# Work up to the first scan of a two-layer kernel reordered: late layernorm earlier, B, C and dt's low rank part in one product

## What was changed

In the late layernorm's path, GpSimd normalises its two late chunks ahead of the skip matrices (with factor and offset in place of subtract and multiply), and TensorE transposes the late half ahead of the last early block of the input projection. The warm-up is 24 products in place of 32. For the early half dt's low rank part, B and C come from one product by tokens (160 columns); ScalarE takes both out of PSUM, TensorE transposes the low rank part, and ScalarE copies it again. The late half's low rank part is computed by rows as before, but ahead of most of the early half's dt projection and into a buffer of its own, so that dt's projections of both halves follow each other. ScalarE's and TensorE's orders are set to match, and a silu table load stands one instruction earlier.

```diff
--- before.py
+++ after.py
@@ -148,7 +148,8 @@
         c_sb = xn[0:NS, 0:HC, :].rearrange("p c d -> p (c d)")
         dtr = xn[:, HC:HC + 2, :].rearrange("p c d -> p (c d)")
         sign0 = xn[:, HC + 2:TC, :]
-        u_late = [u[:, 0, :], u[:, 1, :], sign0.rearrange("p c d -> p (c d)"), dtr]
+        lr_sb = sign0.rearrange("p c d -> p (c d)")
+        u_late = [u[:, 0, :], u[:, 1, :], dtr, lr_sb]
 
         with ExitStack() as before:
             wcol0 = sbt(before, "wcol0", [P, KC, 2 * D])
@@ -333,10 +334,10 @@
             "hist_added": "Pool: that part of a block of the late half",
             "conv_done": "DVE: the other taps",
             "hc_ready": "Act: silu of the convolution",
-            "x_mm": "PE: dt's low rank part of a half",
-            "dtr_ready": "Act: the same in SBUF",
+            "x_mm": "PE: dt's low rank part: early half's transposed, late half's",
+            "dtr_ready": "Act: dt's low rank part: early half's by tokens, by rows, late half's by rows",
             "dt_mm": "PE: a block of half of dt's projection",
-            "bc_mm": "PE: B and C by tokens of a half, then C by rows",
+            "bc_mm": "PE: B and C by tokens of a half (the early one with dt's low rank part), then C by rows",
             "bc_out": "Act: the same in SBUF",
             "dt_ready": "Act: softplus of a block of a half",
             "skip_ready": "Pool: the skip weights as diagonal matrices, then B of the second step",
@@ -570,7 +571,7 @@
                 last.then_inc(s["ln_T"], 1)
 
             pe.wait_ge(s["constants_set"], 4)
-            keep_warm(32, 0)
+            keep_warm(24, 0)
             pe.wait_ge(s["c_silu"], 1)
             pe.wait_ge(s["ld_mod0"], 16)
             for n in range(2 * KC):
@@ -596,17 +597,35 @@
             pe.wait_ge(s["ld_win"], 16)
             pe.wait_ge(s["ln_h"], 1)
             pe.wait_ge(s["ln_h1"], 1)
-            for j in range(EC):
+            for j in range(EC - 1):
                 in_proj(0, j, 4 + j)
             ln_transpose(0, 0, 1)
+            in_proj(0, EC - 1, 4 + EC - 1)
 
 
             def half(th):
                 return slice(th * HT, (th + 1) * HT)
 
 
-            def low_rank(th, j, b):
-                return mm(ps[:, b, :], wx[:, j, 0:R0], hc[:, j, half(th)], start=j == 0, stop=j == EC - 1)
+            def late_low_rank(j, b):
+                pe.wait_ge(s["hc_ready"], EC + j + 1)
+                return mm(ps[:, b, :], wx[:, j, 0:R0], hc[:, j, half(1)], start=j == 0, stop=j == EC - 1)
+
+
+            def early_x_proj(j):
+                pe.wait_ge(s["hc_ready"], max(j + 1, 2))
+                for c in range(HC):
+                    at = c % 2 * (R0 + 2 * NS)
+                    last = mm(ps[:, 4 + c // 2, at:at + R0 + 2 * NS], hc[:, j, c * P:(c + 1) * P], wx[:, j, :],
+                              start=j == 0 and c % 2 == 0, stop=j == EC - 1 and c % 2 == 1)
+                return last
+
+
+            def low_rank_transpose(b):
+                pe.wait_ge(s["dtr_ready"], 1)
+                for c in range(HC):
+                    last = nc.tensor.transpose(ps[:, b, c * P:(c + 1) * P], lr_sb[:, c * P:(c + 1) * P], ident[:])
+                last.then_inc(s["x_mm"], 1)
 
 
             def bc_by_tokens(th, j, b):
@@ -625,11 +644,11 @@
 
 
             def dt_proj(th, j):
-                if th == 0 and j == EC - 1:
+                if th == 0 and j == 0:
                     pe.wait_ge(s["bc_out"], 1)
                 if th and j == EC - 1:
                     pe.wait_ge(s["dt_ready"], EC + 1)
-                mm(ps[:, DT_BANKS[th][j], :], wdt[:, j * P:(j + 1) * P], dtr, start=True, stop=True).then_inc(s["dt_mm"], 1)
+                mm(ps[:, DT_BANKS[th][j], :], wdt[:, j * P:(j + 1) * P], lr_sb if th else dtr, start=True, stop=True).then_inc(s["dt_mm"], 1)
 
 
             def u_transpose(src, b):
@@ -643,20 +662,23 @@
                     pe.wait_ge(s["ln_h"], 1 + KC)
                 in_proj(1, j, j)
 
+            late_in_proj(0)
+            late_in_proj(1)
             pe.wait_ge(s["ld_mix"], 32)
-            pe.wait_ge(s["hc_ready"], 1)
-            low_rank(0, 0, 4)
-            for j in range(EC):
-                late_in_proj(j)
+            early_x_proj(0)
+            early_x_proj(1)
+            late_in_proj(2)
+            late_in_proj(3)
+            early_x_proj(2)
+            early_x_proj(3).then_inc(s["bc_mm"], 1)
+            late_low_rank(0, 0)
+            late_low_rank(1, 0)
+            low_rank_transpose(6)
+            late_low_rank(2, 0)
+            pe.wait_ge(s["dtr_ready"], 2)
+            dt_proj(0, 0)
+            late_low_rank(3, 0).then_inc(s["x_mm"], 1)
             for j in range(1, EC):
-                pe.wait_ge(s["hc_ready"], j + 1)
-                last = low_rank(0, j, 4)
-            last.then_inc(s["x_mm"], 1)
-            for j in range(EC):
-                last = bc_by_tokens(0, j, 5)
-            last.then_inc(s["bc_mm"], 1)
-            pe.wait_ge(s["dtr_ready"], 1)
-            for j in range(EC):
                 dt_proj(0, j)
 
 
@@ -666,15 +688,12 @@
                     pe.wait_ge(s["uT_sb"], 2)
                 u_transpose(u[:, j % 2, :], U_BANKS[j])
 
-            pe.wait_ge(s["hc_ready"], NH * EC)
-            for j in range(EC):
-                last = low_rank(1, j, 0)
-            last.then_inc(s["x_mm"], 1)
             early_u(0)
-            c_transpose(0, 1)
-            pe.wait_ge(s["dtr_ready"], 2)
+            pe.wait_ge(s["dtr_ready"], 3)
             for j in range(EC):
                 dt_proj(1, j)
+                if j == 0:
+                    c_transpose(0, 1)
                 if j == 1:
                     early_u(1)
 
@@ -1235,8 +1254,8 @@
             ln_root(0, 1)
             late_norm(0)
             last_tap(0, 1)
+            nc.scalar.preload_act_table_set("silu_and_others")
             last_tap(0, 2)
-            nc.scalar.preload_act_table_set("silu_and_others")
             conv_silu(0, 0)
             modulate(0, 1, 0, 0, 1, 0)
             last_tap(0, 3)
@@ -1245,17 +1264,26 @@
             conv_silu(0, 2)
             last_tap(1, 1)
             conv_silu(0, 3)
+            conv_silu(1, 0)
             last_tap(1, 2)
-            conv_silu(1, 0)
             last_tap(1, 3)
             conv_silu(1, 1)
 
 
-            def low_rank_out(th, b):
-                act.wait_ge(s["x_mm"], th + 1)
-                if th:
-                    act.wait_ge(s["dt_mm"], EC)
+            def early_x_out():
+                act.wait_ge(s["bc_mm"], 1)
+                parts = ps[:, 4:6, 0:2 * (R0 + 2 * NS)].rearrange("p b (c n) -> p b c n", c=2)
+                A(lr_sb.rearrange("p (b c r) -> p b c r", b=2, c=2), parts[:, :, :, 0:R0], ACT.Copy).then_inc(s["dtr_ready"], 1)
+                A(bct[:, 0:HC, :].rearrange("p (b c) n -> p b c n", c=2), parts[:, :, :, R0:], ACT.Copy)\
+                    .then_inc(s["bc_out"], 1)
+
+            def early_low_rank_out(b):
+                act.wait_ge(s["x_mm"], 1)
                 A(dtr, ps[:, b, :], ACT.Copy).then_inc(s["dtr_ready"], 1)
+
+            def late_low_rank_out(b):
+                act.wait_ge(s["x_mm"], 2)
+                A(lr_sb, ps[:, b, :], ACT.Copy).then_inc(s["dtr_ready"], 1)
 
             def bc_out(th, b):
                 act.wait_ge(s["bc_mm"], 2 * th + 1)
@@ -1271,16 +1299,18 @@
                 z, bias = ps[:, DT_BANKS[th][j], :], small0[:, j, 5:6]
                 A(dt_[:, j, half(th)], z, ACT.Softplus, bias=bias).then_inc(s["dt_ready"], 1)
 
-            low_rank_out(0, 4)
+            early_x_out()
             conv_silu(1, 2)
+            early_low_rank_out(6)
             conv_silu(1, 3)
-            bc_out(0, 5)
             nc.scalar.preload_act_table_set("softplus")
-            for j in range(EC):
+            softplus(0, 0)
+            late_low_rank_out(0)
+            for j in range(1, EC):
                 softplus(0, j)
-            low_rank_out(1, 0)
+            softplus(1, 0)
             c_out(0, 1)
-            for j in range(EC):
+            for j in range(1, EC):
                 softplus(1, j)
             nc.scalar.preload_act_table_set("exp_and_others")
 
@@ -1492,15 +1522,15 @@
             pool.wait_ge(s["constants_set"], 4)
             pool.wait_ge(s["c_silu"], 1)
             nc.gpsimd.tensor_copy(scb[:], over(scs[:].unsqueeze(3), [P, 2, KC, P])).then_inc(s["constants_set"], 1)
+            pool.wait_ge(s["ln_scale"], 2)
+            for c in range(HC + HC // 2, TC):
+                ts(xn[:, c, :], x[:, c, :], rs[:, c:c + 1], nmr[:, c:c + 1], ALU.mult, ALU.add)\
+                    .then_inc(s["constants_set"], 1)
+
             pool.wait_ge(s["ld_ident"], 16)
             pool.wait_ge(s["ld_small"], 16)
             tt(skip[:], over(ident[:].unsqueeze(1), [P, EC, P]), over(small0[:, :, 6:7], [P, EC, P]), ALU.mult)\
                 .then_inc(s["skip_ready"], 1)
-
-            pool.wait_ge(s["ln_scale"], 2)
-            for c in range(HC + HC // 2, TC):
```

(4 more changed lines are left out.)

## What the kernel has to compute

```python
h = layernorm(x) * (1 + ca) + sa                      # (1024, 256)
h, gate = split(h @ in_proj_w.T)                      # 512 channels each
h = silu(causal_conv(h, conv_w, K=4) + conv_b)
dt, B, C = split(h @ x_proj_w.T, [128, 128 + 16])     # 128 + 16 + 16 columns
dt = softplus(dt @ dt_proj_w.T + dt_proj_b)           # 512 channels
dA = exp(dt[..., None] * A); dBu = (dt * h)[..., None] * B
s_t = s_(t-1) * dA_t + dBu_t                          # scan over tokens, 16 states a channel
y = sum_n s_t * C_t + h * D; y = y * silu(gate); out = y @ out_proj_w.T
```

## Where the time went without the edit

| | us |
|---|---|
| median of 3 runs | 365.42 (365.07 to 365.45) |
| span of the profiled execution, slowest core | 347.1 (cores 343.9 to 347.1) |
| PE busy | 319.3 (92%) |
| DVE busy | 264.6 (76%) |
| ACT busy | 242.7 (70%) |
| POOL busy | 178.7 (52%) |

### One profiled run, no edit

One profiled execution on the slowest core, in us unless ns is written; L12 is line 12 of the kernel. 1 busy time (PEld: TensorE's weight loads), 2 busy tenths in 40 slices (PEclk: granted clock), 3 DMA queues, 4 the chain that ended last, 5 costly groups with the idle time before them and its releaser, 6 DMA issues.

```text
span 347.1 us, 5913 instructions; the slowest of 8 cores (343.9 to 347.1 us)
## 1 busy us (share of the span) xinstructions
PE 319.3 (92%) x2257; PEld 258.5 (74%) x2257; DVE 264.6 (76%) x430; ACT 242.7 (70%) x399; POOL 178.7 (52%) x95
## 2 busy tenths in 40 slices
PE   8999998989988998979889999989897999998995
PEld 3544658978877786769778899878775977685884
DVE  1589428988999989999988899995379666614675
ACT  3686649899999899997998699944425584134311
POOL 1131101999999988989999999821000001000142
PEclk9999899999999999999999999999999999999899
DMA  7910004021212331380162221001799400000000
GB/s 181 324 64 1 0 6 122 32 60 30 62 34 59 60 58 40 52 238 16 30 179 51 51 54 32 0 2 28 236 321 341 191 0 2 1 0 0 2 2 18
DMA packets 10828, 25.87 MB, mean 75 GB/s; under 512 B 2576, under 2 KB 3216, under 8 KB 10032
## 3 DMA queue, kind: packets, MB, share of 16 engines
q1 hardware_dynamic: 10512, 25.46, 26.2%
q10 hardware_dynamic: 288, 0.03, 0.1%
HBM read 25.29 MB, written 0.20 MB: 73 GB/s over the span
## 4 chain that ended last, share of the span: by engine, by line
PE 53%; POOL 20%; ACT 12%; DVE 7%; issue 6%; POOLq 0%; DVEq 0%; ACTq 0%
POOL st_ring L1559 17%; PE ps L721 4%; PE ps L701 4%; PE ps L751 4%; PE ps L538 4%; ACT dA_ring L1295 4%; ACT sw L1306 4%; PE ps L586 4%; PE ps L1093 3%; PE ps L912 3%; PE ps L632 3%; PE ps L699 2%; PE ps L1063 2%; PE ps L543 2%; PE ps L609 2%
## 5 line engine op out<-in xcount | busy, mean ns | idle before, releaser
L1559 POOL TENSOR_TENSOR st_ring<-st_ring,cbc 128x2048 f32<-128x2048 f32 x31 | 141.2, 4569 | 4.9 <-DVE st_ring L1758 3.4
L1306 ACT ACTIVATE sw<-uT,bct 128x512 f32<-128x512 f32 x120 | 85.3, 711 | 9.8 <-PE ps L701 8.0
L1295 ACT ACTIVATE dA_ring<-dt_,aneg 128x512 f32<-128x512 f32 x128 | 90.1, 709 | 0.0
L1758 DVE TENSOR_TENSOR_SCAN st_ring<-dA_ring,carry,ps 128x512 f32<-128x512 f32 x64 | 78.2, 1268 | 6.1 <-ACT dA_ring L1295 2.7
L1758 DVE TENSOR_TENSOR_SCAN st_ring<-dA_ring,ps 128x512 f32<-128x512 f32 x64 | 74.4, 1205 | 5.6 <-ACT dA_ring L1295 2.9
L701 PE MATMUL ps<-ident,sw 128*128 128x128 f32 x480 | 73.2, 275 | 5.8 <-DVE st_ring L1758 3.2
L721 PE MATMUL ps<-ident,st_ring 128*128 128x128 f32 x480 | 70.7, 274 | 2.6 <-POOL st_ring L1559 2.6
L701 PEld LDWEIGHTS ps<-ident,sw 128*128 128x128 f32 x480 | 55.2, 142 | 10.8 <-DVE st_ring L1758 6.5
L721 PEld LDWEIGHTS ps<-ident,st_ring 128*128 128x128 f32 x480 | 56.7, 143 | 8.2 <-issue 4.5
L1597 POOL TENSOR_TENSOR g<-hT,g 128x512 f16<-128x512 f32 (+1 forms) x6 | 6.7, 1118 | 44.7 <-DVE g L2107 44.7
L1588 POOL TENSOR_TENSOR ks<-kk,wkt 128x512 f32<-128x512 f32 x1 | 1.6, 1567 | 47.4 <-ACT wkt L1437 47.4
(11 more groups left out here) (342 smaller groups left out, 503.8 us busy)
## 6 DMA issues: line engine op xcount, KB each, us to landing
cbc<-c_rows SPq DMA_DIRECT2D x31, 256.0 KB, 3.5
w<-in_w_dram SPq DMA_DIRECT2D x3, 1600.0 KB, 22.4
x<-in_x_dram SPq DMA_DIRECT2D x2, 512.0 KB, 7.4
wmix<-in_win_dram SPq DMA_DIRECT2D x2, 512.0 KB, 9.6
wg<-in_wg_dram SPq DMA_DIRECT2D x1, 1024.0 KB, 9.3
wu<-in_wu_dram SPq DMA_DIRECT2D x1, 1024.0 KB, 12.2
wd<-in_wd_dram SPq DMA_DIRECT2D x1, 1024.0 KB, 15.4
dt_<-in_wcol_dram SPq DMA_DIRECT2D x1, 768.0 KB, 8.5
```

What stands on the lines that cost most here:

```text
L1295: A(dA_ring[:, i % (2 * EC), :], dt_[:, j, half(th)], ACT.Exp, scale=aneg[:, n, j:j + 1])\
L1306: ins = A(sw[:, k % 2, c, :], uT[:, th * HC + c, :], ACT.Copy, scale=bct[:, th * HC + c, n:n + 1])
L1559: tt(states, states, over(cbc[:, k % RING, :].unsqueeze(1), [P, EC, HT]), ALU.mult).then_inc(s["cmul_done"], 1)
L1758: V.tensor_tensor_scan(st_ring[:, r, j, :], dA_ring[:, i % (2 * EC), :], ps[:, 4 + i % 3, :], first, ALU.mult, ALU.add).then_inc(s["scan_d ...
```

## Timing with the edit

Faster: a run takes 4.3% less time than it did.

| | before | after |
|---|---|---|
| median, 7 runs each | 365.21 us (363.66 to 390.28) | 350.73 us (347.78 to 363.51) |
| slowest core's span in the profiled execution | 347.1 us | 346.0 us |
| median span of a die's cores, profiled execution | 345.3 and 346.0 us | 344.7 and 343.3 us |

The ratio is 0.957 with a 95% interval of 0.949 to 0.965: faster, and by nearly three times the 5.1 us of the forecast. But the spans of the two profiled executions differ by 1.1 us only. In some executions of either kernel two, four or six cores are held at a granted TensorE clock of 0.81 from about 20 to 181 us, which lengthens their spans by some 15 us; all 7 executions behind the 365.21 us lie where the times of such executions lie, and 4 of the 7 behind the 350.73 us had no such core. The ratio above sets the one kind against the other.

A forecast was written before the change was run, and what follows sets the result against it. The prediction took the path ahead of the first scan, mainly TensorE's, as the bound: -1.7 (start), -0.3 (table load) and -3.1 us (stretch from 31.8 us) sum to -5.1 us, giving 360.3 us, range 358.8 to 362.8 us.

The forecast's parts named there:

- the 5.1 us of the forecast: Ahead of the first scan: summed gain -1.7 - 0.3 - 3.1 us, putting that scan near 49 us and the time at 360.3 us.
- the base: Whole kernel: the starting time from which the forecast took its 5.1 us to reach 360.3 us.
- the warm-up's 1.7 us: Kernel start: eight fewer warm-up products at about 0.21 us each bring the shift and scale columns forward 1.7 us.
- the strongest rival named in the forecast: Input projections: clock falls to half after fewer warm-ups and 0.9 us waiting; about +5 us, 367 us; slower given 0.07.
- The reordered stretch: Ahead of the first scan: joint product 4.3 us for 6.9, transposes +0.45, lost filler +0.86, table load moved -0.3.
- The clock behind the narrow products: Early dt products: clock 0.50 after 3.5 us of 32-column products; 5.21 us should become 3.43, saving 1.8 us.
- should reach the end whole: From the first scan on: the 31 later steps are unchanged, so the scan's forward shift carries fully to the end.

## Looking back

### Why the measured time is 14 us lower, and the forecast of 5 was wrong in size

**Main cause of the measured difference.** In part of the executions two, four or six cores are held at a granted clock of 0.81 between 20 and 181 us, with either kernel, and the time is then 12 us (after) to 15 us (before) longer. For the kernel before, 35 further executions have the clock of every core on record: 10 without such a core took 349 to 355 us, 25 with one 363.5 us and more. All seven executions first timed of the kernel before, whose clocks are not on record, lie in the upper range by their times (363.66 us and more); of the kernel after four of the seven had no held core. With the clocks of every core recorded on the same chip, the kernel before took 365.45 us and the kernel after 361.47 us, and one in seven of after's executions was free of held cores, as one in seven and one in eleven of before's. The change itself is worth 4.0 us, 1.1%, where cores are held (3.2 us against a second set of seven of the kernel before), and about 1 us where none is (349.3 us, median of 5, against 350.3, median of 10 on two chips; the two sets overlap). That the rest, some 10 us, is the mix of executions is shown; what decides when cores are held is not. The count of warm-up products gives no order: with 16, 2 of 13 executions were free of it, with 24, 8 of 22, and with 32, 16 of 63 (seven of these told by their times alone). With 32 it was 2 of 26 on one chip and 14 of 30 on another. Whether the change has a part in the share is open as well: 5 of 14 executions of the kernel after were free of held cores, 10 of 42 of the kernel before. The Trainium skill, page "TensorE: Matmul & The Clock Gate", section "Seeing it yourself", tells of a peak-current limit that takes a whole die to 13/16 of the clock once a third core of it runs dense products. 13/16 is the 0.81 of the traced windows, but here pairs of cores were taken and the others of the same die often left at 0.99, and the measurement decides. Whether it is that limit no run here shows.

**The step of the forecast that failed first: the base.** It took a trace in which no core was held, with a slowest span of 347.1 us, and subtracted its sum from a time of 365.42 us, as if the 18.3 us between them were fixed. In executions recorded with both, time and slowest span lie about 2 us apart (347.78 and 346.0; 363.49 and 361.7). The gap of 18.3 us said that the timed executions were of another kind than the traced one. Where cores are held the kernel after takes 361.5 us, near the 360.3 us that was forecast, but by luck: the warm-up's 1.7 us did not come, 1.0 us of the shift was lost near the end, and held cores gained more than the others.

**Warm-up, forecast -1.7 us, measured none.** Eight fewer warm-up products were to bring the start forward by their own 1.7 us, because the weights were taken to have landed 2 us before. That was read from one core of the trace before, where they landed at 8.95 us and the warm-up ended at 11.41. On its other seven cores they landed 0.8 us before the end of the warm-up at most, and on four of them after it. Over the eight cores the columns began at 10.85 us (9.77 to 11.41) with 32 products and at 10.16 us with 24, then waiting for the transfer (1.61 us on one core). GpSimd's part of the late layernorm, which was to come 1.7 us earlier too, began at 18.6 us before and 18.5 us after in the mean. The gap had a price: the clock fell to 0.50 around the first input projection on several cores, and the way from there to the first scan rose from 35.64 us, which it is with 32 products on every undisturbed core, to 36.18 us in the mean. With the 32 products put back the kernel after had its undisturbed cores (mean clock 0.975 or more) at 342.7 us instead of 344.1; in the traces most of that lies near the end, where fewer clock falls came, and not at the start. The gain from an earlier start and the loss behind it cancel: the kernel before with only the 24 products had undisturbed cores at 345.6 us against 345.8. So the strongest rival named in the forecast, a clock that falls after fewer warm-ups, did occur, with 0.5 us in the mean where it had been given 5.

**The reordered stretch, forecast -1.6 us, measured -1.67.** The terms were a saving of 2.6 us by one product of 160 columns (measured 4.36 us in place of 6.92), a cost of 0.45 us for transposes and of 0.86 us for a product of the low rank part that had stood in an idle gap and no longer does, and a saving of 0.3 us by a table load moved. Without any clock fall the way from the first input projection to the first scan went from 37.31 to 35.64 us. The sum of this part was right; of its terms only the joint product was measured by itself. One assumption in it was not right: the early transposes of the late half were to hold TensorE for 0.9 us, waiting for GpSimd, but GpSimd's two chunks took 1.10 us in the new form, not 2.45, and TensorE hardly waited (0.24 us ahead of its first weight load, on all eight cores of the trace after; in a second trace of the same kernel one core of eight waited 2.06 us).

**The clock behind the narrow products, forecast -1.8 us, measured -1.7 us, but on three of eight cores of the trace that was read.** In the kernel before, the 16 products of 32 columns stood together, and the granted clock then fell to 0.5. The forecast took this from the one core it looked at; five others kept 1.00 and needed 37.3 us instead of 39.0. In a second trace of the same kernel all four undisturbed cores fell. The mechanism is borne out: with the same products merely mixed among wide ones all eight cores need 37.3 us, and with the joint product none of 32 traced cores fell there. It is not the whole of it, since the kernel before with 16 warm-up products kept 1.00 behind the same narrow products on all eight cores; what else must come together is open. On the held cores of the unedited kernels the fall happened four times of four before and never after, and it cost more: from the first input projection to the first scan they took 43.9 to 45.8 us before and 40.7 to 41.2 after, which is why the change is worth 3.5 us on held cores and 1.7 on others.

**The shift "should reach the end whole": it did through the scans, not after them.** The first scan came 2.35 us earlier in the mean (forecast 5.1), the scans took 168.8 us in both, and the part behind them 123.8 us before and 124.8 after. There the clock fell at 288 us, behind short products, on five of eight cores after and on none before, for 1.7 us on the same eight products. It is not the change's own: in second traces it hit two of eight cores before and three of eight after, and five of eight with the narrow products mixed. Why it picks the cores it does is open, and so is whether the shift makes it more frequent.

### What to carry to other kernels

Set the time beside the span of the traced execution before forecasting; if they differ by more than in other runs (here by 18.3 us, where 2 us is usual), the trace is of another kind of execution than the times, and only spans at equal granted clock may be compared. Read a clock fall on all cores before pricing it, since one core's 1.7 us may be 0.6 us in the mean. Keep narrow products from standing together: together they came before a clock fall on 11 of 16 cores of the unedited kernel, mixed with wide products or widened they cost no clock in the five traces taken; and cut a warm-up only after reading on every core when the first real work's data lands.

### What was not expected of the hardware

- Cores were held at 0.81 in pairs (cores 2 and 3, 6 and 7; 0 and 1, 6 and 7), from about 20 us until shortly after 180 us, in both kernels and at every warm-up, while the other pair of the die often stayed at 0.99; after 184 us the scans went on at 1.00.
- In 5 of 91 recorded executions two to four cores had a mean clock of 0.80 to 0.86 over the whole execution, and the times were 381.5 to 391.1 us. None of these was traced.
- A held core can fall to 0.50 behind narrow products and then comes back to 0.81, not to 1.00 (0.50 at 40 to 44 us, 0.64 at 44 to 48 us, 0.81 from 48 us).
- GpSimd normalised two 128x256 chunks in 1.10 us by factor and offset, in 2.45 us by subtract and multiply, with the same kind of per-row operands and on every core traced. No run changed the operations alone; the place in GpSimd's order differs too.
- The first tokens reached the cores at different times, 4.6 to 9.6 us after the start by the first use, so the same order of work gave different gaps on each core.
